# Eleven idle matmuls laid into TensorE's gaps where the selective scan of a hybrid layer begins

## The chip, the cores and the metric

The kernel runs on all 8 NeuronCores of one Trainium2 chip, four to a die. Each core works on its own two of the sixteen sequences and no core talks to another. The metric is the device time of the slowest core, in microseconds (us).

## The reference

The input is x of shape (16, 256, 128). Four parts follow each other, each added to x after a layer norm:

```python
x = x + attention(layernorm(x))   # 16 heads, 64 landmarks, the inverse by 6 iterations
x = x + ffn(layernorm(x))         # fft, sparse weights, ifft: one 128x128 matrix, and a bias
x = x + mamba(layernorm(x))       # the stage of the change
x = x + ffn(layernorm(x))
```

The third part is the one that matters here:

```python
x_, res = split(x @ W_in)                       # 256 channels each
u = silu(conv(x_) + conv_b)                     # a causal convolution with 4 taps
delta, Bm, Cm = split(u @ W_x)                  # 64, 16 and 16 columns
delta = softplus(delta @ W_dt + b_dt)
state = exp(delta * A) * state + delta * Bm * u # over 256 steps, 16 states a channel
y = (sum over the 16 states of state * Cm + u * D) * silu(res)
out = y @ W_out
```

## The kernel before

Each core holds both of its sequences (numbered 0 and 1, `b` in the code) in SBUF. There is no loop over tiles: every engine runs a list of steps written out by hand in the table `ORDER`. A step has a name, a unit and a sequence: `b.1/0` is step b, unit 1, sequence 0. The two sequences go through the same steps shifted against each other, so that one fills the waits of the other. Each engine takes its list strictly in order and a step waits on semaphores for what it needs.

The selective scan is cut in 8 units of 2 states each. For one unit k of one sequence:

- TensorE's step `b.k` (function `pick_b`, line 672) spreads the two rows of B over all 128 partitions, into PSUM bank 1 of the sequence, by two bf16 matmuls from `bcs`. It is called a pick of B here.
- VectorE's step `drive.k` (line 1314) multiplies them with delta*u (`du`) into PSUM banks 2 and 3. For some units TensorE makes this product itself (step `drive` on TensorE, line 657) from the turned `duT` and diagonal matrices that ScalarE writes (`diag`).
- ScalarE's step `decay.k` (line 945) computes exp(delta*A).
- VectorE's step `scan.k` (line 1330) runs the recurrence.
- GpSimd's step `scan.k` (line 1053), or VectorE's `hc`, multiplies with C, which came by DMA: `write_c` stores the rows of C (`c_rows`) to DRAM, and `read_c.k` (line 364, tile `c_ring`) reads them back spread over all partitions.
- TensorE's step `sum.k` (line 691) adds the unit into PSUM bank 0 by matmuls with the identity. For unit 0 of a sequence it adds u*D by four records more at line 696.

Around the change TensorE's list runs thus: `conv/1` (lines 596 and 599), `res/1` (607), `x2T/1` (380), `b.0/0` (672), `duT/0` (644), `b.1/0` (672), `delta/1` (623), `bc/1` (632 and 636), `b.3/0` (672), `sum.0/0` (691 and 696), `b.0/1` (672), `duT/1` (644), and then `drive.2/0` and `drive.1/1` (657). The first picks are `b.0/0` and `b.1/0` for sequence 0 and `b.0/1` for sequence 1. `b.0/0` waits for VectorE's splitting of the B rows (`bcs`, line 1289) and for `c_rows`; `b.1/0` for VectorE's `drive.0/0`; `delta/1` for `u` of sequence 1 (VectorE, line 1272); `duT/1` for `du` of sequence 1 (VectorE, line 1300).

`keep_busy(bank, n)` (line 394) issues n idle matmuls: a 128x128 block of the zeroed bf16 tile `idle` against its 512 columns, written to a PSUM bank that nobody reads before it is written anew. The table `IDLE` says how many stand at which step, for sequence 0 and 1. The kernel before has ten at the very start (x), one at `xn/0`, one at the landmarks of sequence 0 (pool), and three ahead of `norm/1`. In `pick_b` they are issued only where no earlier unit was driven by VectorE, so once a sequence, at `b.0`, ahead of the waits for `bcs` and `c_rows`. In `delta_rows` they stand between the wait for `conv1_ready` and the wait for `u_ready`.

Each fp32 matmul of the program shows as two records in the trace, a bf16 one as one.

Of the kernel before, what the change touches and what calls it, by code (L numbers as in the profile page):

```python
# [32 lines left out]

IDLE = {"x": (10, 0), "xn": (1, 0), "pool": (1, 0), "K": (0, 0), "N": (0, 0), "Y0": (0, 0), "square": (0,) * 2 * NITER,
        "cube": (0,) * 2 * NITER, "proj": (0, 0), "norm": (0, 3), "conv": (0, 0),
        "delta": (0, 0), "b": (0, 0)}
SPARE = B - 1
POOL_UNITS = (range(NU), range(NU - 1))
PE_UNITS = ((2, 4, 6), (1, 3, 5))
# [1370 lines left out]
```

How the kernel before makes its waits and increments, by code:

```python
    def __call__(self, eng, ins):  # L156
        self.n += 1
        ins.then_inc(self.sem, 1)
        eng.wait_ge(self.sem, self.n)
# [170 lines left out]
        @block.sync  # L330
        def _(sp):
            for b in range(B):
                sp.dma_start(xin[:, b], x[b].rearrange("(t p) c -> p t c", p=P)).then_inc(x_in[b], 16)
            sp.dma_start(wqkv[:, :], W_attn).then_inc(I["qkv_in"], 16)
            sp.dma_start(tb[:, P:], tab[:, P:]).then_inc(I["tab_in"], 16)
            sp.wait_ge(x_in[B - 1], 16)
            for dst, src in ((df[:, :], dft), (wre[:, :], w_re), (wim[:, :], w_im), (wproj[:, :], W_proj),
                             (wout[:, :, :], W_out.rearrange("(t p) c -> p t c", p=P)), (turned[:, :, :], turned_w),
                             (bias_b[:, :], bias.rearrange("(a c) -> a c", a=1).broadcast_to([P, C]))):
# [14 lines left out]
            def write_c(b, _):  # L355
                sp.wait_ge(S["c_rows_ready"], b + 1)
                sp.dma_start(c_dram[b], c_rows[b][C0:C0 + NS, :]).then_inc(E["c_written"][b], 16)
# [1 line left out]
            def read_c(b, k):  # L359
                if k == 0:
                    sp.wait_ge(E["c_written"][b], 16)
                if k >= SLOTS:
                    sp.wait_ge(E["hc_ready"][b], k - SLOTS + 1)
                sp.dma_start(c_ring[b][:, k % SLOTS, :, :], c_dram[b, NQ * k:NQ * (k + 1), :].rearrange("(a n) t -> a n t", a=1)
                             .broadcast_to([P, NQ, T])).then_inc(c_in[b][k % SLOTS], 16)
# [40 lines left out]
            def landmarks(b):  # L406
                pe.wait_ge(I["qkv_in"], 16)
```

## Time and profile before

| what | value |
|---|---|
| device time, median of 3 runs | 156.13 us (155.64 to 162.48) |
| span of the slowest core of the profiled execution | 153.9 us |
| spans of its eight cores | 151.4 to 153.9 us |
| TensorE busy on the slowest core | 141.9 us, 92% of the span |
| VectorE, ScalarE, GpSimd busy | 126.5, 84.2, 61.3 us |

The profile is of one execution, and for that it gives spans alone: from the first to the last instruction of a core. The device time holds something around that as well; the median stands 2.2 us above the span of the profiled execution, and the lowest of the three runs 1.8 us above it. The granted clock of TensorE is given as a share of 2.4 GHz: 1.00 is 2.4 GHz and 0.50 is 1.2 GHz.

### The profile page before, as it was taken

How to read it: one execution, taken by the hardware profiler on the slowest of the kernel's cores; microseconds unless marked ns; L12 is line 12 of the kernel's file. 1: busy time of each engine (PE TensorE's matmuls, PEld its weight loads, DVE VectorE, ACT ScalarE, POOL GpSimd, SP SyncE). 2: the span in 40 equal slices, each digit the busy share in tenths (PEclk: the TensorE clock that was granted, in tenths of full speed). 3: DMA queues.
4: the chain of work that ended last, by engine and by line, in shares of the span. 5: the costliest groups of instructions: out<-in, count | busy, mean ns of one | idle time of the engine just before them, and what ended most of it. 6: DMA issues, size and time to landing. Idle time of an engine off the chain costs nothing.

```text
span 153.9 us, 3698 instructions; the slowest of 8 cores (151.4 to 153.9 us)
## 1 busy us (share of the span) xinstructions
PE 141.9 (92%) x1488; PEld 102.9 (67%) x1489; DVE 126.5 (82%) x219; ACT 84.2 (55%) x203; POOL 61.3 (40%) x57
## 2 busy tenths in 40 slices
PE   6899999999999999999979849949899999999991
PEld 2487777697987979796866727638528446645780
DVE  2669997488688678488788899878999999999983
ACT  3344993340570831525388787999994797040011
POOL 8025039007436455001000005003999599796100
PEclk9999999999999999999999995977999999999999
DMA  4686400000000000000000161047327411000002
GB/s 98 147 200 143 78 6 0 4 6 0 4 4 0 4 4 0 4 4 0 4 0 0 20 186 73 4 80 261 70 76 123 96 63 56 0 0 0 4 0 68
DMA packets 8049, 7.29 MB, mean 47 GB/s; under 512 B 2496, under 2 KB 5728, under 8 KB 8032
## 3 DMA queue, kind: packets, MB, share of 16 engines
q1 hardware_dynamic: 7888, 6.99, 18.7%
q8 instruction: 12, 0.20, 0.5%
q10 hardware_dynamic: 144, 0.07, 0.3%
q14 instruction: 5, 0.04, 0.1%
HBM read 6.76 MB, written 0.29 MB: 46 GB/s over the span
## 4 chain that ended last, share of the span: by engine, by line
PE 72%; DVE 10%; ACT 5%; DMA 5%; issue 4%; POOL 3%; DVEq 0%; POOLq 0%
PE PS L502 18%; PE PS L691 14%; PE PS L657 5%; DMA c_ring<-c_dram 4%; PE PS L623 4%; PE PS L394 3%; POOL arena L1053 3%; PE PS L539 3%; PE PS L465 3%; PE PS L545 3%; PE PS L455 3%; PE PS L387 2%; PE PS L439 1%; PE PS L484 1%; PE PS L552 1%
## 5 line engine op out<-in xcount | busy, mean ns | idle before, releaser
L1053 POOL TENSOR_TENSOR arena<-arena,c_ring 128x1024 f32<-128x1024 f32 x15 | 34.9, 2357 | 37.3 <-DVE arena L1330 37.3
L1330 DVE TENSOR_TENSOR_SCAN arena<-arena,PS 128x1024 f32<-128x1024 f32 x16 | 36.0, 2276 | 0.6 <-PE PS L657 0.5
L945 ACT ACTIVATE arena<-delta,negA 128x255 f32<-128x255 f32 x64 | 26.8, 494 | 10.1 <-DVE arena L1330 10.1
L502 PEld LDWEIGHTS PS<-work 64*64 64x64 f32 x832 | 27.3, 133 | 4.1 <-issue 3.4
L502 PE MATMUL PS<-work 64*64 64x72 f32 x832 | 29.3, 224 | 0.0
L691 PE MATMUL PS<-arena,tb 128*128 128x512 f32 x60 | 27.9, 598 | 0.5 <-POOL arena L1053 0.5
L1038 POOL TENSOR_TENSOR work<-work 128x576 f32<-128x576 f32 (+1 forms) x12 | 14.6, 1226 | 21.0 <-DVE work L1163 17.6
L691 PEld LDWEIGHTS PS<-arena,tb 128*128 128x128 f32 x60 | 10.8, 190 | 11.1 <-issue 8.5
L781 ACT ACTIVATE work<-work 128x576 f32<-128x576 f32 (+1 forms) x12 | 7.1, 605 | 11.2 <-DVE work L1171 11.2
L657 PE MATMUL PS<-arena 128*128 128x256 f32 x48 | 12.6, 414 | 0.1
L1314 DVE TENSOR_TENSOR PS<-PS,du 128x1024 f32<-128x1024 f32 x10 | 12.1, 1223 | 0.5
L789 ACT ACTIVATE chains<-mv,eps_c 128x2 f32<-128x2 f32 x8 | 2.4, 297 | 18.3 <-DVE mv L1074 18.3
L657 PEld LDWEIGHTS PS<-arena 128*128 128x128 f32 x48 | 9.8, 211 | 3.6 <-issue 2.2
L1163 DVE SCALAR_TENSOR_TENSOR work<-work,PS 128x576 f32<-128x576 f32 x12 | 9.0, 752 | 2.8 <-PE PS L502 2.8
L1171 DVE SCALAR_TENSOR_TENSOR work<-PS,work 128x576 f32<-128x576 f32 x10 | 7.6, 756 | 2.3 <-POOL work L1038 1.3
L781 ACT ACTIVATE arena<-PS 128x512 f32<-128x512 f32 (+1 forms) x10 | 7.9, 788 | 0.5 <-PE PS L465 0.5
L781 ACT ACTIVATE arena<-tb,bT 128x128 f32<-128x128 f32 x24 | 7.6, 388 | 0.0
L858 ACT ACTIVATE arena<-arena 128x1024 f32<-128x1024 f32 x4 | 4.2, 1054 | 5.2 <-DVE arena L1194 5.2
L394 PE MATMUL PS<-idle 128*128 128x512 bf16 x14 | 5.9, 578 | 1.3 <-DVE one_c L1368 1.2
L623 PE MATMUL PS<-u,wxdt 128*128 128x256 f32 x16 | 5.6, 510 | 1.5 <-DVE u L1272 1.5
L838 ACT ACTIVATE arena<-PS,nmaxN 128x256 f32<-128x256 f32 x16 | 6.3, 536 | 0.0
L1187 DVE TENSOR_REDUCE nmaxL<-PS 128x16 f32<-128x1024 f32 x4 | 4.9, 1225 | 1.4 <-PE PS L539 1.4
(184 smaller groups left out, 235.9 us busy)
## 6 DMA issues: line engine op xcount, KB each, us to landing
c_ring<-c_dram SPq DMA_DIRECT2D x16, 256.0 KB, 5.3
df<-in_dft SPq DMA_DIRECT2D x1, 320.0 KB, 3.5
xin<-in_L_attn_a_x SPq DMA_DIRECT2D x2, 128.0 KB, 2.8
win<-in_L_attn_b_W_in SPq DMA_DIRECT2D x1, 256.0 KB, 5.1
convw_b<-in_L_attn_b_conv_w SPq DMA_DIRECT2D x1, 256.0 KB, 5.4
xT<-in_xT SPq DMA_DIRECT2D x2, 128.0 KB, 3.3
out_x<-m_xn SPq DMA_DIRECT2D x2, 128.0 KB, 2.0
wqkv<-in_L_attn_a_W_attn SPq DMA_DIRECT2D x1, 192.0 KB, 4.2
```

The costliest lines, as they stand in the source:

```text
L394: pe.matmul(dst[:, :], idle[:, 0:P], idle[:, :], start=True, stop=True)
L502: mm = pe.matmul(pairs(b)[h, q, c0:ZC], lhs[b][h, q, 0:NL], rhs[b][h, q, c0:ZC], start=True, stop=True)
L623: mm = pe.matmul(bank(b, 0)[:, e * T:(e + 1) * T], wxdt[:, d, e * P:(e + 1) * P], u[b][:, d, :], start=(d == 0), stop=(d == DT - 1))
L657: mm = pe.matmul(banks(b, 2, 2)[:, d, :].rearrange("p (n t) -> p n t", t=T)[:, :, t * P:(t + 1) * P], duT[b][:, t, d * P:(d + 1) * P], dia ...
L691: mm = pe.matmul(bank(b, 0), ident, hc[b][:, k % 2, :, n, :], start=(k == 0 and n == 0), stop=(k == NU - 1 and n == NQ - 1))
L781: return act.activation(dst, src, ACT.Copy, scale=scale)
L945: ins = act.activation(dA[b][:, k % 2, d, n, 1:T], delta[b][:, d, 1:T], ACT.Exp, scale=negA[:, d, NQ * k + n:NQ * k + n + 1])
L1038: pool.tensor_tensor(Gz[b][:, :, c0:ZC], Gz[b][:, :, c0:ZC], Sz[b][:, :, c0:ZC], ALU.subtract).then_inc(E["G_ready"][b], 1)
L1053: pool.tensor_tensor(hc[b][:, k % 2].rearrange("p d n t -> p d (n t)"), hst[b][:, k % 2].rearrange("p d n t -> p d (n t)"), c_ring[b][:, k ...
L1163: dve.scalar_tensor_tensor(out=Sz[b][:, :, :], in0=Yz[b][:, :, :], scalar=Y_IN_S, in1=pairs(b)[:, :, 0:ZC], op0=ALU.mult, op1=ALU.add).the ...
L1314: dve.tensor_tensor(driven(b), bank(b, 1).rearrange("p (n t) -> p n t", t=T).unsqueeze(1) .broadcast_to([P, DT, NQ, T]), du[b][:, :, :].un ...
L1330: dve.tensor_tensor_scan(flat(hst[b][:, k % 2]), flat(dA[b][:, k % 2]), flat(driven(b)), 0.0, ALU.mult, ALU.add).then_inc(E["h_ready"][b], 1)
```

## The change

Two entries of the table `IDLE` change. Nothing else does.

```diff
-        "delta": (0, 0), "b": (0, 0)}
+        "delta": (0, 2), "b": (3, 6)}
```

By the code above, three idle matmuls are issued ahead of `b.0/0`, two ahead of `delta/1` (behind `b.1/0`), and six ahead of `b.0/1`. The orders of the other four engines are the same. The rows below are TensorE's, each row one or several instructions in a row, with their line; a name's end tells the sequence (`bcs_0` belongs to sequence 0).

The first place is where the scan of sequence 0 starts: `x2T/1`, then the first two picks of sequence 0 with its `duT/0` between them, then `delta/1` and `bc/1`.

```order
 L607 MATMUL PS<-xpT_1,win 128x256 x2
 L380 MATMUL PS<-tb,x2_1 128x128 x2
+L394 MATMUL PS<-idle 128x512 x3
 L672 MATMUL PS<-bcs_0,pick_s 128x256 x2
 L644 MATMUL PS<-tb,du_0 128x128 x4
 L672 MATMUL PS<-bcs_0,pick_s 128x256 x2
+L394 MATMUL PS<-idle 128x512 x2
 L623 MATMUL PS<-u_1,wxdt 128x256 x4
 L632 MATMUL PS<-u_1,wbc 80x256 x2
```

Nothing has changed places. Three idle matmuls stand ahead of the pick `b.0/0`, and two between the pick `b.1/0` and the projection of delta of sequence 1.

The second place is the first pick of sequence 1, behind the first sum of sequence 0.

```order
 L691 MATMUL PS<-arena_0,tb 128x512 x2
 L696 MATMUL PS<-u_0,ddiag 128x256 x2
+L394 MATMUL PS<-idle 128x512 x6
 L672 MATMUL PS<-bcs_1,pick_s 128x256 x2
 L644 MATMUL PS<-tb,du_1 128x128 x4
```

Six idle matmuls stand between the last matmul of `sum.0/0` and the pick `b.0/1`, with `duT/1` behind it.

## Rows read from the trace of the kernel before

**Rows 1.** The page of the kernel before, span and granted clock in 40 slices of it

```profile
span 153.9 us, 3698 instructions; the slowest of 8 cores (151.4 to 153.9 us)
...
PEclk9999999999999999999999995977999999999999
```

**Rows 2.** Spans and mean granted TensorE clock of five of the eight cores

```profile
core 0: 153.2 us, clock 0.989
...
core 2: 153.9 us, clock 0.977
core 3: 152.0 us, clock 1.000
...
core 5: 153.8 us, clock 0.977
...
core 7: 152.1 us, clock 0.997
```

**Rows 3.** Busy time and clock by stretch, core 2 (window, length, engines' busy us, PEclk, DMA, GB/s)

```profile
92.00:94.00 2.00, 2.00 (x5) 1.58 (x6) 1.96 (x1) 1.97 (x5) 0.00 (x0) 0.52 0.43 164
...
102.00:104.00 2.00, 1.68 (x6) 1.58 (x7) 1.88 (x3) 2.00 (x6) 0.00 (x0) 0.58 0.82 159
```

**Rows 4.** The same view, core 0

```profile
90.00:92.00 2.00, 0.59 (x3) 0.34 (x4) 2.00 (x4) 1.97 (x5) 0.00 (x0) 0.96 0.48 182
```

**Rows 5.** TensorE in order of time, core 2 (start us, us, engine, line, tiles, form)

```profile
88.17 0.38 PE L380 MATMUL PS<-tb,x 128*128 128x128 f32 x2
89.22 0.39 PE L672 MATMUL PS<-bcs,pick_s 128*128 128x256 bf16 x2 [0.67 <-DVE bcs L1289]
...
91.03 0.39 PE L672 MATMUL PS<-bcs,pick_s 128*128 128x256 bf16 x2 [0.98 <-DVE PS L1314]
91.91 3.60 PE L623 MATMUL PS<-u,wxdt 128*128 128x256 f32 x8 [0.48 <-DVE u L1272]
...
99.87 0.38 PE L672 MATMUL PS<-bcs,pick_s 128*128 128x256 bf16 x2
102.32 1.11 PE L644 MATMUL PS<-tb,du 128*128 128x128 f32 x4 [2.07 <-DVE du L1300]
103.22 4.86 PE L657 MATMUL PS<-arena 128*128 128x256 f32 x16
```

**Rows 6.** TensorE in order of time, core 3

```profile
91.78 1.97 PE L623 MATMUL PS<-u,wxdt 128*128 128x256 f32 x8 [0.49 <-DVE u L1272]
...
98.15 1.03 PE L696 MATMUL PS<-u,ddiag 128*128 128x256 f32 x4
99.57 0.39 PE L672 MATMUL PS<-bcs,pick_s 128*128 128x256 bf16 x2 [0.39 <-DVE bcs L1289]
101.08 0.66 PE L644 MATMUL PS<-tb,du 128*128 128x128 f32 x4 [1.12 <-DVE du L1300]
101.57 1.89 PE L657 MATMUL PS<-arena 128*128 128x256 f32 x8
104.82 1.96 PE L657 MATMUL PS<-arena 128*128 128x256 f32 x8 [1.35 <-DVE arena L1330]
```

**Rows 7.** Idle matmuls (tile idle) on core 2, shortest, median and longest in ns

```profile
L394 PE MATMUL PS<-idle x14: 377/634/634, 1.2 to 83.5; 128*128 128x512 bf16 x14
```

**Rows 8.** TensorE in order of time, core 0, idle matmuls ahead of norm/1

```profile
83.01 0.81 PE L394 MATMUL PS<-idle 128*128 128x512 bf16 x3
```

**Rows 9.** TensorE in order of time, core 2, idle matmuls at the start

```profile
1.19 4.88 PE L394 MATMUL PS<-idle 128*128 128x512 bf16 x11 [1.19 <-DVE one_c L1368]
```

**Rows 10.** Chain that ended last, core 3 (start us, us, what)

```profile
98.95 3.85 DMA c_ring<-c_dram
...
102.83 1.88 issue
```

**Rows 11.** Chain that ended last, core 2

```profile
100.16 5.70 DMA c_ring<-c_dram
...
105.91 0.42 issue
```

## The prediction

> **What bounds the kernel now.** I read the page first. It gives the span of the slowest core, 153.9 us, and a line for TensorE's granted clock in 40 slices. That line is 9 (full, or nearly) everywhere but in slice 25, a 5, and in slices 27 and 28, two 7s [rows 1]. A slice is 3.85 us, so the clock was low somewhere in 92 to 96 us and again in 100 to 108 us. Nothing else in the page stands out like this: TensorE is the busiest engine and at full clock nearly throughout, so time lost to a low clock is the first suspect.
>
> I next read the spans of all cores, and here the case shows itself. They fall into three groups by their mean clock. Cores 2 and 5 have 0.977 and 153.9 and 153.8 us; cores 0 and 1 have 0.989 and 153.2 us; the other four have 1.000 (0.997 on core 7) and spans from 151.4, the lowest of the page, to 152.1 us [rows 1, 2]. All eight run the same program. The metric is the slowest core, so what counts is not the mean over the eight but whether any one of them loses its clock.
>
> Where was it lost? The busy time by stretch shows on core 2 a clock of 0.52 in 92 to 94 us and of 0.58 in 102 to 104 us [rows 3]. With a share of 0.50 (1.2 GHz) as the lower level, 0.52 over 2 us means 1.92 us at it, and 0.58 means 1.68 us: the falls begin at about 92.1 and 102.3 us. On core 0 the share of 0.96 in 90 to 92 us puts the beginning at 91.8 us [rows 4]. Cores 0 and 1 have this first fall only.
>
> What did TensorE do before it fell? Its rows in order of time show, on core 2, 0.67 us idle before the pick b.0/0, 0.98 us before b.1/0 and 0.48 us before delta/1: 2.13 us idle between the end of x2T/1 at 88.55 us and 91.91 us. The first fall comes right behind them. Ahead of the second fall stands one gap of 2.07 us, before duT/1 [rows 5].
>
> What a fall costs is read in two ways. By the operations: the eight records of delta/1 take 3.60 us on core 2 [rows 5] and 1.97 us on core 3, which kept its clock [rows 6], so 1.63 us more; duT/1 then starts at 102.32 us instead of 101.08, 1.24 us late, since part of the loss lies beside ScalarE and VectorE. The sixteen records at line 657 behind it, 103.22 to 108.08 us, take 4.86 us [rows 5], where the same work at full clock takes 1.89 us for the first eight and 1.96 for the others [rows 6], so 1.01 us more. By the spans: 153.2 against 152.0 or 152.1 us is 1.1 to 1.2 us for the first fall, and 153.9 against 153.2 is 0.7 us for the second [rows 2]. The second way holds what other work hides, and I use it.
>
> **The change part by part.** It removes nothing and moves nothing. It adds eleven idle matmuls, all on TensorE. Their price at full clock: the three on core 0 take 0.81 us from the first start to the last end [rows 8]; one has 0.377 us from start to end when the clock is full (the shortest there was) [rows 7], so two starts lie (0.81 - 0.377) / 2 = 0.217 us apart. At 1.2 GHz the eleven at the start take 4.88 us, one 0.634 us, so (4.88 - 0.634) / 10 = 0.425 us each [rows 7, 9].
>
> *Three ahead of b.0/0.* They need 0.65 us. The gap there is 0.67 us [rows 5], and they are issued before the pick's wait, thus from its start. Cost 0; bounds 0 to 0.1 us.
>
> *Two ahead of delta/1.* They need 0.43 us in a gap of 0.48 us that ends as u of sequence 1 comes from VectorE [rows 5]. Cost 0; bounds 0 to 0.15 us, as the cover is 0.05 us wide and the engine may want a little between two kinds of work. Queued behind them are delta/1 and bc/1, for which ScalarE waits.
>
> *Six ahead of b.0/1.* They need 6 x 0.217 = 1.30 us. With the clock kept, the row of line 696 starts at 98.15 us and lasts 1.03 us, the pick starts at 99.57 and duT/1 at 101.08 us [rows 6]. The six now run from about 99.1 to 100.4 us, the pick starts some 0.8 us later than before and ends at about 100.8. It is wanted by VectorE's drive of sequence 1, which waits for du as well, and behind it stands duT/1, which waits for du until 101.08 us anyway [rows 6]. The cover is 0.3 us wide. Cost 0; bounds 0 to 0.1 us.
>
> *What they take away.* Of the 2.13 us idle ahead of the first fall, 0.98 us before b.1/0 is left, and 0.1 us at most in the two filled gaps. Is this few enough? Core 3 has, with its clock kept, 0.39 and 1.12 us idle within 1.9 us of each other before 101.08, and a gap of 1.35 us before 104.82 us [rows 6]; cores 4, 6 and 7 repeat these rows within 0.01 us, and have no fall there either. So 1.5 us idle close together lost nothing on four cores, and what the change leaves is less than that. I expect the first fall gone on every core.
>
> Without the first fall the second has no ground either: cores 2 and 5 had the gap of 2.07 us because bc/1 came late. With the first fall gone they have core 3's 0.39 and 1.12 us, and the six fill most of it. So the six are a safeguard whose own gain I put at 0; they matter only if the first fall stays.
>
> At this place a rule of the Trainium skill speaks against the change. The rows show no pause longer than 0.98 us ahead of the first fall and 2.07 us ahead of the second [rows 5]. The skill's page "TensorE: Matmul & The Clock Gate", section "HAM oscillation — how this bites in real kernels", ties a fall to one long pause of TensorE between bursts of matmuls, such as a wait for a DMA. By that rule these short gaps harm nothing, the falls have another cause, and the change buys nothing.
>
> *The sum.* The slowest core without a fall ended at 152.1 us (core 7) [rows 2]. Against the 153.9 us of the slowest core now that is -1.8 us. The idle matmuls' bounds are 0 to 0.35 us together; I take 0.1, near the lower end, for the two narrow covers. Span after: 152.2 us. The profile gives no device time of its own execution; the median of the runs, 156.13 us, lies 2.2 us above the span, and I take this as what lies around it, with 0.5 us of doubt since another run took 155.64 (which would also fit an execution in which no core fell twice: 153.2 + 2.2 = 155.4). So 152.2 + 2.2 = 154.4 us, 1.1% less.
>
> **The rivals.**
>
> *A: the falls stay.* For it: four cores had the very same gaps and kept their clock [rows 2, 6], so the gaps alone do not decide it, and 0.98 us of them stays. Against it: on all four that fell, the fall follows the gaps at once, and no other slice of core 2 shows a low clock [rows 1]. Time if they all stay: 156.1 us; if the second one alone goes, 155.4 us. The rule of the skill named above would give the first.
>
> *B: slower, since the idle matmuls themselves run at 1.2 GHz.* This is one mechanism, and its place is the six. It decides if the clock is low as they run, as it would if the first fall came a little later than now. Each then takes 0.425 us, and six 2.55 us. On a core with the first fall, the pick b.0/1 starts at 99.87 us [rows 5]; it would start at 102.4 and duT/1 0.23 us behind it at 102.65 instead of 102.32: +0.3 us. The two ahead of delta/1 would take 0.85 us in a gap of 0.48: +0.4 us. In all +0.7 us on top of today's time: 156.8 us. For it: the covers are narrow. Against it: no fall began before 91.8 us [rows 4], when the five of the first place are already through. The six cost something from 0.37 us each upwards, (102.32 - 99.87 - 0.23) / 6.
>
> *C: the cores wait for C together.* With no fall all eight read C of sequence 1 at the same time. Today four are 1.2 us behind the others (100.16 us on core 2, 98.95 on core 3) [rows 10, 11]. The first read takes 3.85 us on core 3, where 1.88 us are to spare behind it [rows 10], and 5.70 us on core 2, where only 0.42 us follow until the product with C starts [rows 11]. On core 3 the product starts 3.85 + 1.88 us after the issue, thus 5.8 us. If every first read took 5.7 us as on core 2, nothing would be late. If company cost half as much again as it cost core 2 over core 3 (0.9 us, an estimate from these two rows), the read would take 6.6 us and the product start 0.8 us late: up to 155.2 us.
>
> **How the numbers follow.** The forecast, falls gone at no cost: 0.71. A: 0.14. B: 0.04. C with at least 0.4 us: 0.08. Something else: 0.03. The time is 154.4 us. Its own range is 153.8 (half a microsecond less around the span) to 155.2; A reaches 155.4 to 156.1 and B lies above. I let the range go to 156.0, so that about 0.15 is left out above and a little below. A measurement of this kernel tells about 2% (3.1 us) from no change; the forecast gains 1.1%, and neither A, B nor C leaves that band. Faster by over 2% would need 153.0 us: 0.03. Slower by over 2% would need 159.3 us: 0.02. Within 2%: 0.95.
>
> **What would show it.** In the profile of the changed kernel all eight cores would have a mean clock of 0.99 or more, with no stretch below 1.00 between 84 and 150 us, and spans of 151.4 to 152.3 us. The gap before b.0/0 would be under 0.1 us, that before b.1/0 still 0.98, that before delta/1 under 0.1, and delta/1 would take 1.97 us on every core. b.0/1 would start at about 100.4 us and duT/1 still at 101.1. The time would be wrong if one core still falls (A), if delta/1 or VectorE's drive of sequence 1 starts later than on core 3 now (the narrow covers), or if the first read of C lands after VectorE's first scan of sequence 1 (C).

## The result

| kernel | device time, us | of so many runs |
|---|---|---|
| before, beside the experiments | 155.48 (154.50 to 156.20) | 75, in four batches |
| before, first comparison | 155.39 (154.49 to 156.13) | 10 |
| changed, first comparison | 154.38 (154.08 to 155.01) | 7 |
| before, in the batch of e9 | 155.20 (154.57 to 156.04) | 19 |
| changed, again (e9) | 154.21 (154.15 to 155.03) | 9 |

The ratio of the changed kernel to before is 0.994 (95% interval 0.991 to 0.997) in the first comparison and 0.994 (0.992 to 0.996) in the second: faster by 0.6%, 1.0 us each time. The interval leaves out 1, and the gain is far inside 2%. Left out of all medians here are executions that were slower as a whole, mostly with two to four cores of one die at a lower mean clock, under either kernel: 15 of 22 of the changed kernel and 12 of 22 of before in the first comparison (with them in, its medians are 161.89 and 161.12 us), 5 of 80 of before later, and one each of e1 (352.03 us, the one that was profiled) and e6 (157.6 us).

The page of the changed kernel, its span and granted clock, as [rows 1] for before:

```profile
span 152.3 us, 3720 instructions; the slowest of 8 cores (151.6 to 152.3 us)
...
PEclk9999999999999999999999999999999999999998
```

The spans and mean clocks of its cores, as [rows 2]:

```profile
core 0: 151.8 us, clock 1.000
core 1: 152.3 us, clock 1.000
core 2: 151.9 us, clock 1.000
core 3: 151.7 us, clock 0.999
core 4: 152.1 us, clock 0.997
core 5: 152.3 us, clock 0.997
core 6: 151.6 us, clock 1.000
core 7: 152.0 us, clock 1.000
```

The two groups of cores that had lost their clock are gone. All eight lie at 0.997 or more, the slowest at 152.3 us. The 9s of the clock line run through, but for the last slice, when TensorE has finished.

TensorE in order of time on core 5, the slowest of the changed kernel, as [rows 5]:

```profile
88.39 0.81 PE L394 MATMUL PS<-idle 128*128 128x512 bf16 x3
89.23 0.39 PE L672 MATMUL PS<-bcs,pick_s 128*128 128x256 bf16 x2
...
91.04 0.39 PE L672 MATMUL PS<-bcs,pick_s 128*128 128x256 bf16 x2 [0.98 <-DVE PS L1314]
91.27 0.59 PE L394 MATMUL PS<-idle 128*128 128x512 bf16 x2
91.83 1.99 PE L623 MATMUL PS<-u,wxdt 128*128 128x256 f32 x8
...
99.15 1.46 PE L394 MATMUL PS<-idle 128*128 128x512 bf16 x6
100.44 0.38 PE L672 MATMUL PS<-bcs,pick_s 128*128 128x256 bf16 x2
101.22 0.66 PE L644 MATMUL PS<-tb,du 128*128 128x128 f32 x4 [0.40 <-DVE du L1300]
```

Four things are to be seen. The gap of 0.67 us before b.0/0 (89.23) is gone and the 0.98 us before b.1/0 stays. The gap before delta/1 is gone as well, and delta/1 starts at 91.83 us, where core 2 of before started it at 91.91; it takes 1.99 us instead of 3.60. The six take 1.46 us from the first start to the last end, 99.15 to 100.61, and b.0/1 starts at 100.44. duT/1 follows at 101.22 us and still waits 0.40 us for du, so the six are under cover.

The chain that ended last on the same core, as [rows 10, 11]:

```profile
99.08 5.70 DMA c_ring<-c_dram
...
105.25 0.28 POOL arena L1053
```

Here a second loss shows. The first read of C of sequence 1 takes 5.70 us, and the product with C starts at 105.25 us, 6.17 us behind the issue of the read. On five of the eight cores of this profile it starts 5.81 to 5.84 us behind it. So the product is 0.36 us late on core 5. Core 1 has the same span of 152.3 us with its product on time, so the late read is not what holds the slowest span of this execution above 152.1 us.

### The profile page after: what moved, and what is told of

It is laid out like the page before. It is cut to its first block, busy times and chain, and to the rows that moved or that the text cites. A ratio compares the mean times of both kernels' runs of the same rounds, so it can differ in the third digit from the quotient of the medians.

```text
span 152.3 us, 3720 instructions; the slowest of 8 cores (151.6 to 152.3 us)
## 1 busy us (share of the span) xinstructions
PE 140.5 (92%) x1500; PEld 101.1 (66%) x1500; DVE 126.4 (83%) x219; ACT 84.1 (55%) x203; POOL 61.3 (40%) x57
## 4 chain that ended last, share of the span: by engine, by line
PE 67%; DVE 9%; ACT 8%; DMA 7%; issue 4%; POOL 3%; DVEq 0%; POOLq 0%
PE PS L502 18%; PE PS L691 14%; PE PS L657 5%; DMA c_ring<-c_dram 4%; POOL arena L1053 3%; PE PS L539 3%; PE PS L465 3%; PE PS L545 3%; PE PS L455 3%; PE PS L387 2%; ACT arena L945 2%; DMA xin<-in_L_attn_a_x 2%; PE PS L439 1%; ACT work L886 1%; PE PS L484 1%
## 5 line engine op out<-in xcount | busy, mean ns | idle before, releaser
L657 PE MATMUL PS<-arena 128*128 128x256 f32 x48 | 11.5, 383 | 1.4 <-DVE arena L1330 1.4
L657 PEld LDWEIGHTS PS<-arena 128*128 128x128 f32 x48 | 8.8, 190 | 4.5 <-issue 3.4
L394 PE MATMUL PS<-idle 128*128 128x512 bf16 x26 | 8.3, 459 | 1.2 <-DVE one_c L1368 1.2
L394 PEld LDWEIGHTS PS<-idle 128*128 128x128 bf16 x26 | 2.9, 118 | 4.4 <-issue 2.2
```

Of the source, the lines that this page charges most:

```text
L394: pe.matmul(dst[:, :], idle[:, 0:P], idle[:, :], start=True, stop=True)
L657: mm = pe.matmul(banks(b, 2, 2)[:, d, :].rearrange("p (n t) -> p n t", t=T)[:, :, t * P:(t + 1) * P], duT[b][:, t, d * P:(d + 1) * P], dia ...
```

## The experiments

All eleven idle matmuls stand in one table, so most experiments change its last line alone. In the diffs the removed line is the changed kernel's. A core "falls" if its mean clock is under 0.993; in the profiles one fall gives 0.989 and two give 0.977.

**The three alone (e1)**

```diff
-        "delta": (0, 2), "b": (3, 6)}
+        "delta": (0, 0), "b": (3, 0)}
```

> The kernel before with the three idle matmuls ahead of b.0/0 alone; 0.98 and 0.48 us of idle stay ahead of delta/1, 1.46 in all. Theory (idle time summed over several short gaps brings the fall of the clock, and about 1.5 us of it is harmless): no core falls, every mean clock 0.996 or more, slowest span 152.3 us, ratio to before 0.994 as in the changed kernel. Rival (it takes both places, or the six): some cores still at 0.98 to 0.99, slowest span 153.2 us or more, ratio 0.998 to 1.002.

Measured: 154.2 us, ratio 0.993 (0.991 to 0.996), and no fall on any of 80 cores (ten runs of eight). The three alone do the whole work.

**The two alone (e2)**

```diff
-        "delta": (0, 2), "b": (3, 6)}
+        "delta": (0, 2), "b": (0, 0)}
```

> The two idle matmuls ahead of delta/1 alone; 0.67 and 0.98 us stay, 1.65 in all. Theory: no fall, slowest span 152.3 us, ratio 0.994; this is the nearest of the four to the 2.13 us of before, so if one of the parts alone fails, it is this one. Rival (only the pause right ahead of the first pick matters): falls stay as before, ratio 1.000.

Measured: 154.27 us, ratio 0.994 (0.991 to 0.996), no fall on any of 96 cores. So either of the two fillings is enough. In the profile TensorE in order of time on the slowest core has the 0.67 and the 0.98 us in full, and delta/1 starts at 91.81 us:

```profile
89.22 0.39 PE L672 MATMUL PS<-bcs,pick_s 128*128 128x256 bf16 x2 [0.67 <-DVE bcs L1289]
...
91.03 0.39 PE L672 MATMUL PS<-bcs,pick_s 128*128 128x256 bf16 x2 [0.98 <-DVE PS L1314]
91.26 0.59 PE L394 MATMUL PS<-idle 128*128 128x512 bf16 x2
```

**The six alone (e3)**

```diff
-        "delta": (0, 2), "b": (3, 6)}
+        "delta": (0, 0), "b": (0, 6)}
```

> The six ahead of b.0/1 alone. Theory: the first fall stays as often as in before, since the 2.13 us ahead of it are untouched, and the second goes, as the gap of 2.07 us is filled down to about 0.8 us: mean clocks of 0.989 but none of 0.977, slowest span 153.2 us, ratio 0.997 to 1.000. Rival (the six bring the gain): no falls at all, ratio 0.994. Rival (the six cost time where the clock is low): ratio 1.002 or more.

Measured: 155.16 us, ratio 0.998 (0.996 to 1.001). 42 of 96 cores fell once (44%), none fell twice. In the runs of before of all batches 240 of 600 cores fell (40%), 43 of them twice. In the runs of before beside it 83 of 208 cores fell, 14 of them twice. So the six take the second fall away and nothing else that can be measured; the rest of the change carries its gain. TensorE in order of time on core 5, which fell:

```profile
91.99 3.47 PE L623 MATMUL PS<-u,wxdt 128*128 128x256 f32 x8 [0.49 <-DVE u L1272]
95.25 1.25 PE L632 MATMUL PS<-u,wbc 128*80 128x256 f32 x4
...
99.95 1.46 PE L394 MATMUL PS<-idle 128*128 128x512 bf16 x6
101.24 0.38 PE L672 MATMUL PS<-bcs,pick_s 128*128 128x256 bf16 x2
102.28 0.66 PE L644 MATMUL PS<-tb,du 128*128 128x128 f32 x4 [0.66 <-DVE du L1300]
```

delta/1 takes 3.47 us and the fall goes on into line 632, which takes 1.25 us instead of 1.03. The six run from 99.95 us at full clock (1.46 us, as in the changed kernel) and leave 0.66 us before duT/1.

**The five without the six (e4)**

```diff
-        "delta": (0, 2), "b": (3, 6)}
+        "delta": (0, 2), "b": (3, 0)}
```

> The three and the two, without the six. Theory: the same as the changed kernel, no fall on any core, b.0/1 at 99.6 us and duT/1 at 101.1 us, slowest span 152.3 us, ratio 0.994. Rival (the six are needed as well): a fall behind 102 us on some cores, with a mean clock of 0.989, slowest span 152.9 us or more.

Measured: 154.03 us, ratio 0.992 (0.989 to 0.995), no fall on 48 cores, slowest span of the profile 152.2 us. The six are not needed once the first fall is gone.

**One idle matmul (e5)**

```diff
-        "delta": (0, 2), "b": (3, 6)}
+        "delta": (0, 0), "b": (1, 0)}
```

> One idle matmul ahead of b.0/0 instead of three, and none elsewhere: 0.22 of the 2.13 us is filled, 1.91 us stays. Theory (the summed idle decides, a little under 2.13 us): falls become rarer than the 40% of all cores that had one in the runs of before, or are gone; median between 154.3 and 155.2 us. Rival (any work in the first pause will do): none at all, 154.2 us, ratio 0.993. Rival (0.22 us is nothing): 40% as before, 155.4 us.

Measured: 155.31 us, ratio 1.000 (0.997 to 1.002). 33 of 96 cores fell (34%), 7 of them twice, and every run had such a core. With 1.91 us idle the stretch falls about as often as with 2.13 us (64 of 160 cores of before beside it, 40%); with 1.65 us (e2) it never did. TensorE in order of time on core 6, where the gap before b.0/0 is 0.46 us and the seven records of delta/1 that start before 95 us take 3.33 us (all eight take 3.62 us):

```profile
88.55 0.38 PE L394 MATMUL PS<-idle 128*128 128x512 bf16 x1
89.39 0.39 PE L672 MATMUL PS<-bcs,pick_s 128*128 128x256 bf16 x2 [0.46 <-DVE bcs L1289]
...
92.08 3.33 PE L623 MATMUL PS<-u,wxdt 128*128 128x256 f32 x7 [0.49 <-DVE u L1272]
```

**Everything doubled (e6)**

```diff
-        "delta": (0, 2), "b": (3, 6)}
+        "delta": (0, 4), "b": (6, 12)}
```

> Six, four and twelve instead of three, two and six, to measure the price and the covers. Each costs 0.217 us at full clock. The six take 1.30 us in a gap of 0.67 us: b.0/0 0.6 us late, VectorE's drive.0/0 about 0.5 us late. The twelve take 2.60 us from 99.2 us: b.0/1 at 101.8 us, 0.5 to 0.6 us behind the du that VectorE's drive of sequence 1 waits for, so about 0.9 us late with the pick's own 0.4 us. Theory (the single amount just fits its covers): no falls, but 1.0 us lost, slowest span 153.3 us, about 155.3 us, ratio 1.000. Rival (the covers are wide, idle matmuls cost nothing): 154.3 us, ratio 0.994.

Measured: 155.31 us, ratio 0.999 (0.998 to 1.001), no fall on 88 cores, slowest span of the profile 153.6 us. That is 0.9 to 1.1 us over the changed kernel's two medians, as the theory had it. A further one of 157.6 us had one core at a clock of 0.989 and 155.8 us; no profile shows where it fell. TensorE in order of time on the slowest core of e6:

```profile
88.66 1.46 PE L394 MATMUL PS<-idle 128*128 128x512 bf16 x6
89.95 0.38 PE L672 MATMUL PS<-bcs,pick_s 128*128 128x256 bf16 x2
...
91.89 1.03 PE L394 MATMUL PS<-idle 128*128 128x512 bf16 x4
92.75 1.89 PE L623 MATMUL PS<-u,wxdt 128*128 128x256 f32 x8
...
99.69 2.75 PE L394 MATMUL PS<-idle 128*128 128x512 bf16 x12
102.28 0.38 PE L672 MATMUL PS<-bcs,pick_s 128*128 128x256 bf16 x2
```

VectorE in order of time on the same core, its drives of unit 0 of either sequence:

```profile
90.37 1.23 DVE L1314 TENSOR_TENSOR PS<-PS,du 128x1024 f32<-128x1024 f32 x1 [0.26 <-PE PS L672]
...
102.69 1.23 DVE L1314 TENSOR_TENSOR PS<-PS,du 128x1024 f32<-128x1024 f32 x1 [0.99 <-PE PS L672]
```

Twelve take 2.75 us from the first start to the last end; less one matmul's 0.377 us and divided by eleven that is 0.216 us each. VectorE waits 0.26 us for b.0/0 and 0.99 us for b.0/1, which it did not in the changed kernel. Six more idle matmuls ahead of b.0/1 take 1.3 us, and 0.99 us of it comes out as VectorE's wait; the 0.3 us between are the cover, in which VectorE still had other work. An idle matmul costs nothing up to the edge of its cover and its full 0.22 us beyond it.

**The third gap too (e7)**

```diff
                 done = [j for j in range(k) if j not in PE_UNITS[b]]
+                if (b, k) == (0, 1):
+                    pe.wait_ge(S["conv1_ready"], SPARE + 1)
+                    keep_busy(bank(SPARE, 0), 4)
```

> The changed kernel and four more idle matmuls in the gap of 0.98 us ahead of b.1/0 (0.87 us of it), which leaves 0.1 us idle. Theory (the falls are all gone already, and what is left costs nothing): the same time as the changed kernel, 154.3 us, ratio 0.993. Rival (some loss of clock is left): up to 0.5 us faster. Rival (the fourth filling delays b.1/0): slower by 0.1 to 0.3 us.

Measured: 154.25 us, ratio 0.993 (0.990 to 0.995), no fall on 48 cores. No gain and no loss: the pause of 0.98 us that the change leaves costs nothing. In the profile the four run from 89.95 us on core 1, and the pick b.1/0 starts behind them without a pause.

**The reads of C apart (e8)**

```diff
             def read_c(b, k):
...
+                if b == SPARE and k == 2:
+                    sp.wait_ge(c_in[b][0], 16)
```

> The changed kernel, and on the DMA queue the third and fourth read of C of sequence 1 are issued only when the first has landed, so that the first shares the DMA engines with one read instead of three. Theory (rival C of the prediction is what is left: on the slowest core of the changed kernel the first read takes 5.70 us and the product with C starts 0.36 us late): first read in 4 us or less, the product 5.8 us after the issue on every core, slowest span 152.0 us, ratio 0.990 to 0.992. Rival (the late reads are a matter of the other cores' traffic, or nothing waits): 154.3 us, ratio 0.994; if the third read is then late itself, slower.

Measured: 154.15 us, ratio 0.992 (0.989 to 0.994), highest 154.27. In the profile the product with C starts 5.80 to 5.84 us behind the issue on all eight cores; in the changed kernel's it was 5.81 to 6.26 us, and in e9's 5.81 to 6.94. The chain that ended last, on the slowest core of e8:

```profile
99.14 3.78 DMA c_ring<-c_dram
...
102.96 1.97 issue
```

The read takes 3.78 us and 1.97 us are to spare. The gain is small and its interval meets that of the changed kernel, so only the lateness is shown to be gone, not a better median. The expected "4 us or less" did not hold on every core: the longest, on core 4, is 5.00 us, still in time.

**The changed kernel again (e9)**

> The changed kernel itself, on the same chip and against the same runs of before as the next two. No core falls, slowest span 152.2 to 152.5 us, median 154.3 us, ratio 0.992 to 0.994.

Measured: 154.21 us, ratio 0.994 (0.992 to 0.996), no fall on 72 cores. Its profile is of the longest run (155.03 us), and shows what such runs are made of. The spans and clocks of two cores of e9:

```profile
core 2: 153.2 us, clock 1.000
core 3: 153.0 us, clock 1.000
```

The chain that ended last, on core 2 of e9:

```profile
99.11 6.46 DMA c_ring<-c_dram
...
105.61 0.42 issue
```

TensorE in order of time on the same core, the first sum of sequence 1:

```profile
108.45 1.98 PE L691 MATMUL PS<-arena,tb 128*128 128x512 f32 x4 [1.26 <-POOL arena L1053]
```

Cores 2 and 3 kept their clock and still took 153.2 and 153.0 us. On core 2 the first read of C took 6.46 us, and TensorE waited 1.26 us for the product of C, where it waits 0.16 us on the cores whose read is not late. So a late read can cost nearly as much as a fall, only more rarely: three of the nine runs lay above 154.7 us, and none of them had a fall. Only this one was profiled, so for the other two the late read is the likely cause and not a shown one.

**The five and the reads apart (e10)**

```diff
-        "delta": (0, 2), "b": (3, 6)}
+        "delta": (0, 2), "b": (3, 0)}
...
+                if b == SPARE and k == 2:
+                    sp.wait_ge(c_in[b][0], 16)
```

> The three and the two idle matmuls without the six, and the third and fourth read of C of sequence 1 held back until the first has landed. Theory (the five carry the whole gain of the clock, and a late first read is the rest of what the slowest core loses): no fall, the product with C 5.8 us behind the issue of its read on every core, median 154.0 to 154.2 us, 0.1 to 0.3 us under the changed kernel beside it, with fewer runs above 154.4. Rival (holding reads back gives nothing): the same median as the changed kernel.

Measured: 154.11 us (154.07 to 154.23), ratio 0.993 (0.990 to 0.995), no fall on 48 cores, the product with C 5.80 to 5.84 us behind the issue everywhere. Beside it the changed kernel has 154.21 us (154.15 to 155.03). The median is 0.1 us lower, which is not beyond the noise; what goes is the tail above 154.4 us, with six runs against nine as evidence.

**Without the three at norm/1 (e11)**

```diff
-        "cube": (0,) * 2 * NITER, "proj": (0, 0), "norm": (0, 3), "conv": (0, 0),
+        "cube": (0,) * 2 * NITER, "proj": (0, 0), "norm": (0, 0), "conv": (0, 0),
```

> The changed kernel without the three idle matmuls that before has ahead of norm/1. They fill 0.65 us, and 0.56 us idle follows ahead of conv/1: about 1.3 us of idle within 2 us. Theory (a stretch falls only if its summed idle is near 2 us): no fall, the same time as the changed kernel, 154.3 us. Rival (the falls follow any cluster of pauses of over 1 us): falls at about 85 to 88 us on some cores, median 155 us or more.

Measured: 155.47 us, ratio 1.001 (0.999 to 1.003), and 34 of 96 cores fell (35%). The theory failed: it expected no fall. The busy time and clock by stretch on core 6 of e11, as [rows 3]:

```profile
84.00:86.00 2.00, 1.36 (x5) 1.01 (x6) 1.60 (x5) 1.89 (x6) 0.00 (x0) 0.90 0.03 8
86.00:88.00 2.00, 2.00 (x6) 1.64 (x5) 1.89 (x5) 0.55 (x2) 0.00 (x0) 0.50 0.04 9
```

TensorE in order of time on the same core:

```profile
82.33 0.96 PE L636 MATMUL PS<-wx,u 128*128 128x16 f32 x8
84.08 0.44 PE L380 MATMUL PS<-tb,m_xn 128*128 128x128 f32 x2 [0.79 <-DVE m_xn L1094]
85.08 0.70 PE L596 MATMUL PS<-xpT,win 128*128 128x259 f32 x2 [0.56 <-ACT xpT L781]
85.59 3.58 PE L599 MATMUL PS<-xpT,wconv 128*128 128x256 f32 x8
```

Only 0.79 and 0.56 us are idle, 1.35 us, and the clock falls at 85.6 us (0.90 over 84 to 86 us is 0.4 us at 0.50), and the eight records of line 599 take 3.58 us instead of 1.89. In e2 1.65 us never brought a fall. So the summed idle time is not a measure that carries from one stretch to another. One thing that differs is what TensorE does around the pauses: here it is eight records with 16 columns each (line 636) and two transposes (line 380).

**Two at conv/1 instead (e12)**

```diff
-        "cube": (0,) * 2 * NITER, "proj": (0, 0), "norm": (0, 3), "conv": (0, 0),
+        "cube": (0,) * 2 * NITER, "proj": (0, 0), "norm": (0, 0), "conv": (0, 2),
```

> The kernel of e11 (changed, without the three at norm/1) with two idle matmuls ahead of conv/1, behind the pause of 0.79 us that made falls there. They fill 0.43 of the 0.56 us, so 0.79 + 0.13 = 0.92 us stay idle instead of 1.35 us. Theory (in this stretch too the clock is held by filling any of its pauses, not the first one): no falls, median 154.3 us, ratio 0.993. Rival (the pause at norm/1 itself, right behind the records at lines 632 and 636, is what counts): falls at 84.7 to 85.6 us on a third of the cores as in e11, ratio 1.001.

Measured, on another chip than e11: 154.18 us, ratio 0.991 (0.989 to 0.993), no fall on 48 cores, while 36 of the 80 cores of before beside it fell. TensorE in order of time on the slowest core of e12:

```profile
84.39 0.44 PE L380 MATMUL PS<-tb,m_xn 128*128 128x128 f32 x2 [0.79 <-DVE m_xn L1094]
84.67 0.59 PE L394 MATMUL PS<-idle 128*128 128x512 bf16 x2
85.30 0.70 PE L596 MATMUL PS<-xpT,win 128*128 128x259 f32 x2
```

The pause of 0.79 us is still there and the second one is filled. As at the first picks, filling either pause of the stretch will do.

## Why the prediction was right and wrong

**What bounds the kernel: right.** The slowest core is one that has fallen, in each of the 75 runs of before. In 34 of them a core fell twice, and their median is 155.69 us; in the other 41 it is 155.09 us. The 0.6 us between them is near what the second fall was given (0.7).

**What the change takes away: right.** There is no fall on the 128 cores of the changed kernel's 16 runs, and none in e1, e2, e4, e7, e8 and e10, which all keep two or more idle matmuls at the first place. That the six bring nothing of their own is shown by e3 and e4. Rival A (the falls stay) is out. So is the rule behind it as the prediction read it from the Trainium skill ("TensorE: Matmul & The Clock Gate", section "HAM oscillation — how this bites in real kernels"), that only one long pause brings a fall: pauses of 0.67, 0.98 and 0.48 us did it here. The falls are rare with the change, but they are not shown to be impossible: among the 15 times left out above, one had a core at 0.989 and 154.5 us on the die that kept its clock, 1 of 60 such cores, and no profile shows where it fell.

**The reason for "few enough": right at this place, wrong as a measure.** The argument went from core 3, where 1.5 us idle close together did no harm, to less than that never doing any. At the first picks this held (e1, e2, e4). In the stretch of norm/1 1.35 us did bring falls (e11), so the argument doesn't carry beyond its own stretch. The two differ in what runs around the pauses; whether that is the cause stays open, as no run changed it alone.

**The price of the idle matmuls: right.** 0.217 us each and no cost inside the gaps. delta/1 started no later, and duT/1 still waited 0.40 us. The 0.1 us that was added for narrow covers was not there. e6 shows the other side of the covers.

**Rival C: it came true in part, and its sum was read wrong.** The prediction held that a first read of 5.70 us, as on core 2 of before, makes nothing late. The chain of that core, behind the lines of [rows 11], says otherwise:

```profile
106.34 0.17 POOL arena L1053
```

The product starts at 106.34 us, 6.18 us behind the issue, against 5.80 us on core 3: it was 0.37 us late already in the kernel before. Some 0.47 us lie between the landing and the product, so a read is late from about 5.3 us on, not from 5.8. In the changed kernel 5.70 us made the product 0.36 us late on core 5, and 6.46 us made it 1.1 us late in e9. C was given 0.08 with at least 0.4 us; five of the changed kernel's 16 runs took 154.7 us or more without a fall, and the one of them that was profiled shows the late read.

**Rival B: not seen.** It wanted the clock to be low as the idle matmuls run. On core 5 of e3, which had fallen at the first place, the clock was full again when the six ran (1.46 us from 99.95 us).

**The sum: its base is the step that failed.** The gain was put at 1.7 us of device time, from 156.13 to 154.4 us, or 1.1%. It is 1.0 us, 0.6%, in both comparisons. The term "153.9 us of the slowest core now" belongs to an execution with two cores that had fallen twice, and the slowest span of before has its median at 153.7 us. The term of 2.2 us around the span came from setting this one execution beside the median of three runs. Over the 75 runs it is 1.83 us (1.74 to 1.92), and of the three times on record only 155.64 us lies that near above 153.9. So 155.4 to 155.5 us was the base, and not 156.13. The prediction noted 155.64 us, explained it by an execution without a second fall, and went on with 156.13. That 154.4 us was met is luck: the two errors cancel in the time, 152.2 + 2.2 = 154.4, where the slowest span has its median at 152.6 us in the first comparison and 152.4 us in e9, with 1.8 us around it, 154.4 and 154.2. They don't cancel in the gain.

**The range: a term was put at nothing.** The range of 153.8 to 156.0 us was built from falls, covers and reads alone, and gave no chance and no reason for leaving out a time like the 162.48 us that stands among the three of before on record. The median of all 22 times of the changed kernel in the first comparison, 161.89 us, lies outside it; what makes these times long stays open, and before has them as well (161.12 us).

## What to carry to other kernels

Where the metric is the slowest of several cores, a loss that each core has now and then is paid in nearly every run: 40% of the cores fell, and all 75 runs had one. Look at the spans and clocks core by core before the busy times, and take the base of a sum from many runs, split by how many cores were hit, not from the one that was profiled. An idle matmul is free exactly as long as its cover lasts. In both stretches here it was enough to fill one pause nearly whole and leave the rest, while filling a third of one (e5) was not; two idle matmuls (e2) did the work of eleven.

## What the runs showed of the hardware that was not expected

- A fall needs no long pause. With pauses of 0.67, 0.98 and 0.49 us (2.1 us together, between 88.5 and 91.9 us) the granted clock fell to 0.50 on 40% of the cores; with the first cut to 0.46 us on 34%; with the first or the last of them filled on none. In the stretch ahead of conv/1, 0.79 and 0.56 us were enough for 35% (e11), and 0.79 us alone was not (e12), nor 0.56 us alone (the changed kernel). Which core falls changes from run to run with the program unchanged. What makes the two stretches differ was not separated.
- A single pause of 2 us need not bring a fall: on core 2 of before the second fall followed 2.07 us before duT/1, and on core 0 of the same execution 2.12 us at the same place brought none. Of the 240 cores of before that fell, 43 fell twice.
- A fall costs the core 1.3 us here, and a second one 0.7 us: over the 75 runs of before the median span is 151.8 us without a fall, 153.1 us with one and 153.8 us with two. The one ahead of the convolution (e11) costs 1.6 to 1.7 us, since its cores took 153.45 us at the median and the others 151.8.
- With four reads of 256 KB issued within 1.5 us on each core, the first landed after 3.85 us on core 3 of before and 6.46 us on core 2 of e9. With two issued first, it landed after 3.15 to 5.00 us, and the product that needs it was never late on the sixteen cores of two profiles (e8, e10). That the cores' reads hold each other up was not separated from what a core's own four do.
